# LSTM: VectorE computes one direction's low state part behind the other direction's block transpose and sum

**Profile.** How to read it: one execution, slowest core, us unless ns; L and a number is a source line. 1 busy time by engine, 2 the same in 40 slices (tenths; PEclk the granted TensorE clock), 3 DMA queues, 4 the chain that set the end, 5 groups by cost and what they waited for, 6 DMA issues and landing times. The chain is left out here.

```text
span 14431.2 us, 1227869 instructions
## 1 busy us (share of the span) xinstructions
PE 13334.1 (92%) x551472; PEld 9529.9 (66%) x551472; DVE 9440.2 (65%) x38430; ACT 6742.3 (47%) x26036; POOL 943.4 (7%) x4275
## 2 busy tenths in 40 slices
PE   7898699899898996999999999999999999999966
PEld 5566422322223224999999999999999999999932
DVE  4895597694893974666666666666666666666611
ACT  3223277284582771444444444444444444444411
POOL 0000000000000000111111111111111111111100
PEclk9999899999998998999999999999999999999988
DMA  0000000201102002000000000000000000000011
GB/s 4 17 19 5 18 7 11 70 2 55 25 2 68 13 11 76 10 12 10 12 10 9 10 10 12 10 12 10 11 8 10 12 10 12 10 12 8 6 37 38
DMA packets 248348, 253.38 MB, mean 18 GB/s; under 512 B 59856, under 2 KB 224192, under 8 KB 239808
## 3 DMA queue, kind: packets, MB, share of 16 engines
q1 hardware_dynamic: 235168, 218.51, 5.3%
q10 hardware_dynamic: 6144, 12.60, 0.6%
q0 software_dynamic: 6688, 17.84, 0.5%
HBM read 137.11 MB, written 84.97 MB: 15 GB/s over the span
## 5 line engine op out<-in xcount | busy, mean ns | idle before, releaser
L1465 PE MATMUL banks<-l_wh,l_state 128*16 128x128 f16 x524288 | 7985.2, 219 | 95.6 <-DVE l_state L1535 15.7
L1465 PEld LDWEIGHTS banks<-l_wh,l_state 128*16 128x16 f16 x524288 | 7309.1, 90 | 771.8 <-DVE l_state L1535 625.4
L1486 ACT ACTIVATE l_gates<-l_z 128x24 f32<-128x24 f32 x4096 | 913.2, 223 | 4083.7 <-DVE l_z L1524 4065.0
L1045 DVE TENSOR_REDUCE r_best<-banks 128x2 f32<-128x1024 f32 x2048 | 2398.3, 1217 | 50.8 <-PE banks L1038 28.5
L1258 ACT ACTIVATE t_probs<-banks 128x512 f32<-128x512 f32 x4096 | 2121.7, 603 | 398.4 <-PE banks L1209 392.6
L1535 DVE TENSOR_TENSOR l_state<-l_opened,l_squashed 128x16 f16<-128x16 f32 x4096 | 952.3, 232 | 1126.8 <-ACT l_squashed L1496 1126.8
L1529 DVE TENSOR_TENSOR l_kept<-l_gates,l_cell 128x8 f32<-128x8 f32 x4096 | 686.1, 168 | 1219.7 <-ACT l_gates L1486 1219.3
L1209 PE MATMUL banks<-g_qs,g_ks 49*128 49x512 f16 x4096 | 1251.1, 393 | 51.6 <-ACT t_probs L1258 34.6
L1522 DVE STREAM_TRANSPOSE l_turned<-banks 128x128 f32<-128x128 f32 x4096 | 1278.4, 312 | 15.2 <-PE banks L1465 15.2
L1568 POOL COPY l_past<-l_h 128x8 f32 x4096 | 809.4, 198 | 7208.7 <-DVE l_state L1540 7208.7
L1491 ACT ACTIVATE l_opened<-l_gates,l_held 128x8 f32<-128x8 f32 x4096 | 1231.3, 301 | 0.0
(11 more groups left out here) (262 smaller groups left out, 7858.0 us busy)
## 6 DMA issues: line engine op xcount, KB each, us to landing
projections<-p_stage SPq DMA_DIRECT2D x128, 512.0 KB, 3.2
l_xin<-projections SPq DMA_DIRECT2D x1024, 64.0 KB
g_qs<-r_turned SPq DMA_DIRECT2D x1024, 0.2 KB
hidden_states<-l_past POOLq DMA_DIRECT2D x128, 128.0 KB, 3.3
b_past<-hidden_states SPq DMA_DIRECT2D x16, 1024.0 KB
m_weights<-in_L_ffn_w SPq DMA_DIRECT2D x192, 64.0 KB, 1.8
g_qs<-f_oT SPq DMA_DIRECT2D x96, 64.0 KB, 2.8
g_ks<-f_oT SPq DMA_DIRECT2D x96, 64.0 KB, 3.5
```

What stands on the lines that cost most here:

```text
L1045: return c.nc.vector.tensor_reduce(self.best[:, unit % 2, 2 * m:2 * m + 2], c.psum[:, 4 + 2 * (m % 2):6 + 2 * (m % 2), :], AX, ALU.max)
L1465: last = nc.tensor.matmul(c.psum[32 * j:32 * j + ROWS * HALVES, d, 0:COLS], state[:, d, kind, at:at + ROWS * HALVES], wh[:, part, d, e, k, ...
L1486: nc.scalar.activation(gates[:, d, 0:3 * UNITS], z[:, d, 0:3 * UNITS], ACT.Sigmoid, scale=1 / PRODUCT).then_inc(sems["gated"][d], 1)
```

**Old kernel.**

- time, median of 3 (lowest to highest): 14434.32 us (14426.45 to 14454.19)
- profiled execution's own time, its span: 14432.84 us, 14431.2 us
- TensorE: matmuls, weight loads busy: 13334.1 us (92%), 9529.9 us (66%)
- VectorE, ScalarE, GpSimd busy: 9440.2 us (65%), 6742.3 us (47%), 943.4 us (7%)
- first and last block transpose of the LSTM (L1522) begin: 5650.9 us, 13718.8 us
- TensorE clock granted from 8000 to 13000 us: 1.00

**Computes.**

```python
def _lstm_dir(x, Wi, Wh, b):
    def step(carry, xt):
        h, c = carry
        zg = xt @ Wi + h @ Wh + b
        i, f, g, o = jnp.split(zg, 4, axis=-1)
        c = jax.nn.sigmoid(f) * c + jax.nn.sigmoid(i) * jnp.tanh(g)
        h = jax.nn.sigmoid(o) * jnp.tanh(c)
        return ((h, c), h)
    _, hs = lax.scan(step, (h0, h0), jnp.swapaxes(x, 0, 1))
    return jnp.swapaxes(hs, 0, 1)
...
hf = _lstm_dir(h, wif, whf, bf)
hb = _lstm_dir(h[:, ::-1], wibk, whbk, bbk)[:, ::-1]
```

**Patch.** The last product of `finish`, which makes the low part and reports `state_made`, becomes a function of its own, `rest`. VectorE calls it for direction 0 behind `turn(1)`, and for direction 1 behind the next `turn(0)`. No instruction is added or removed, and no size is changed.

```diff
                     nc.vector.tensor_tensor(h[:, d, :], opened[:, d, :], squashed[:, d, :], ALU.mult).then_inc(dve_step[d], 1)
+
+                def rest(d, s):
                     dve.wait_ge(dve_step[d], s * OWN + 4)
                     nc.vector.tensor_tensor(columns(d, 1)[:, 1, :, :], units(h[:, d, :]), columns(d, 0)[:, 1, :, :],
                                             ALU.subtract).then_inc(sems["state_made"][d], 1)
...
                         finish(0, s)
                         turn(1, s)
+                        rest(0, s)
                         finish(1, s)
                         if not (last and u == STEPS - 1):
                             turn(0, r * STEPS + (u + 1))
+                        rest(1, s)
```

**After the run.** Change in run time: -0.5%.

| | before | changed |
|---|---|---|
| median of 6 runs (lowest to highest) | 14430.39 us (14400.86 to 14454.19) | 14344.7 us (14335.94 to 14377.1) |
| ratio, 95% interval | | 0.995 (0.9936 to 0.9965) |
| profiled execution: span | 14431.2 us | 14374.6 us |
| first to last high part of the LSTM (L1535) | 8052.1 us | 7993.5 us |
| so one turn (4095 distances) | 1.966 us | 1.952 us |

A forecast was written before the change was run, and what follows sets the result against it. VectorE's and ScalarE's serial loop, not TensorE, was taken to bound the LSTM; moving the low part frees 0.19 us a turn, z caps the gain at 0.05 to 0.07: 0.065 x 4096 = 266 us, giving 14,170 us, range 14,000 to 14,340.

The forecast's parts named there:

- What bounds the stage before: LSTM stage: VectorE and ScalarE walk one serial loop, not TensorE; its loads stood still 771.8 us, 0.19 us a turn.
- The cap by z: LSTM, one direction's loop through TensorE: 3.81 us for two turns, 1.905 a turn, so 0.05 to 0.07 us of 0.19 kept.
- the third: Last load to transpose in one direction's loop: a matmul of 219 ns and about 0.04 us to hand over, an estimate.
- the 266 forecast: Gain forecast for the LSTM stage: 0.065 us a turn x 4096 turns = 266 us.
- The fourth term: Transpose to next high part in one direction's loop: 1.57 us (9004.68 to 9006.25).
- The late low part costs nothing here: LSTM: half of the loads, 0.89 us, runs ahead of its use; ready about 0.75 us after the high part.
- the way to a slower kernel that the forecast named: Transpose waits for z, low part behind it, TensorE stalls halfway every turn; 0.03 us a turn more, 14,560 us; slower 0.05.

**Why the forecast had the right way and too large a size.**

**The main cause.** VectorE and ScalarE walk through the turns of both directions one after the other; each direction for itself is a loop from its high part through TensorE's product, which is called z here, and the block transpose to its next high part. Moving the low part off the walk did free its place, and the walk was what bounded the LSTM before; but the loop of one direction, as measured after the change, is only 0.7% shorter than the walk (3.903 against 3.932 us for two turns), so the transpose ran into it at once. The changed kernel showed this: the transpose's waits for TensorE rose from 15.2 to 520.8 us in all, and it began 0.325 us behind the last weight load in both directions, in nine turns of ten within 3 ns. Taking 16 of the 128 matmuls from each turn changed the old order by next to nothing (a turn 1.966 to 1.965 us) and the new one by 0.113 us a turn (14344.7 to 13894.78 us). With 32 fewer, a turn of the new order fell to 1.749 us: the place of the low part was worth 0.217 us a turn, some 890 us, had z been ready. As it was, a turn went from 1.966 to 1.952 us.

**What bounds the stage before: right.** The forecast said that VectorE and ScalarE walk one serial loop and that TensorE waits for them. With 16 of 128 matmuls left out of the old order the turn stayed at 1.965 us, and the idle time before TensorE's loads rose from 771.8 to 1686.5 us.

**The cap by z: right in kind, too low in size.** The forecast held that z must be ready and that this caps the gain, and so it was. It added the loop of one direction up to 3.81 us for two turns; measured in the changed kernel it was 3.903 us. Direction 0's terms, in us:

| term | forecast | measured |
|---|---|---|
| high part to first load | 0.29 | 0.286 |
| first to last load | 1.69 | 1.693 |
| last load to transpose | 0.26 (219 ns of a matmul, 0.04 handed over) | 0.325 |
| transpose to next high part | 1.57 | 1.599 |

The step that failed is the third. A matmul of 219 ns was set in from the start of its weight load, and 0.04 us to hand over, an estimate that no row or run shows; in the trace the last matmul starts 54 ns after its load, and the transpose 52 ns after the matmul's end: 54 + 219 + 52 = 325 ns. The missing 0.066 us for two turns are 0.033 us a turn, some 135 us of the 266 forecast. The profile's end of a matmul is modelled, so what can be measured is only the distance from the start of the load to the start of the reader that waits. The Trainium skill (Perfetto Trace Analysis, Tensor Engine Instruction) states that this end is estimated and that the write's acknowledgement and the semaphore's way come behind it. The trace agrees, with 52 ns from that end to the transpose.

**The fourth term mixed one turn with an average.** The 1.57 us came from one turn, while the 1.97 us it was set against was an average with the turns that carry loop branches. Direction 0's own average before was 1.590 us: 0.020 us for two turns, some 40 us. Another 9 ns, some 20 us, are new: the first product behind the gates takes 187 ns instead of 168 where GpSimd's copy runs beside it, and the next one 158 instead of 167. With the low part placed between transpose and sum, where the copy runs earlier, 7 of the 9 ns came back. And the average of a turn before was 1.966 us, not 1.97: 16 us. That brings the 266 us down to about 55. The traces show 58.6 us in this stage, and at equal granted clock of the whole run the runs lie 61 us apart; the medians lie 86 us apart, with an interval of some 51 to 92.

**A check that was at hand.** In the kernel before, the transpose began on average 0.347 us behind the last load in direction 0 and 0.388 us in direction 1. Against the 0.325 us that z needs this leaves direction 0, the tighter of the two, 0.022 us for two turns, 0.011 us a turn, some 45 us. That is what the cap could give if nothing else changed. The 58.6 us of the traces are made up of this 0.022 us, of 0.014 us by which the first load came sooner behind the high part, for a reason that no run shows, of 0.002 us in the loads, and of the new 0.009 us, which go off. The mean of both directions, 0.042 us, would give 86 us; that the medians lie just so far apart is chance. The least distance that the old trace shows, 0.322 us in its lowest twentieth, would have told the third term.

**The late low part costs nothing here: right in the outcome, and in direction 1 by luck.** The forecast had the low part ready 0.75 us after the high part; in the changed kernel it ends 0.88 us after it in direction 0 and 1.15 us in direction 1, while TensorE, where nothing holds it, begins the half that needs it after 1.13 us. So it did stall TensorE halfway through direction 1's products, 0.109 us between two loads instead of 0.045, which the forecast had not expected; but direction 1 had that time to spare: it needs 1.576 us from transpose to high part where direction 0, which sets the pace, needs 1.599. With the low part started 0.22 us earlier, between transpose and sum, the stall was gone, and the kernel took 14340.05 us, against 14344.7; the 16 us between the two traces are about what direction 0 gained by the copy that no longer meets its product. So the way to a slower kernel that the forecast named, TensorE halted in the middle of every turn, did begin, but not where it counts.

**What to carry to other kernels.**

Where two streams alternate between two groups of engines there are two bounds, the serial walk of the shared engine over both and the closed loop of one stream through all engines. Work taken out of the walk pays in full only until the loop binds, so work out both, each from averages over the same turns, before pricing the change. The slack that counts is how long the consumer's input had been ready: read it from the start of the producer's last load to the start of the consumer, against the shortest such distance in the trace, not from idle time or from a modelled end. Read it for each stream by itself, as the tighter one sets the pace.

**What the runs showed of the hardware.**

- Leaving out matmuls did not disturb TensorE's clock in this stage: with 16 and with 32 of 128 left out of the changed kernel the granted clock stayed at 1.00, that is 2.4 GHz, from 8000 to 12000 us, though the loads stood still 0.29 and 0.42 us a turn (1171.8 and 1719.2 us in 4096 turns). The stretch with 32 left out, its busy times of TensorE's matmuls and loads, VectorE, ScalarE and GpSimd, the granted clock, DMA share and GB/s:

```profile
8000.00:12000.00 4000.00, 3469.65 (x219584) 3054.53 (x219576) 2784.69 (x18297) 2132.10 (x11437) 511.63 (x2359) 1.00 0.04 12
```

- GpSimd's copy of 128x8 and VectorE's product of two SBUF tiles, begun within 0.01 us of each other, disturb each other little. The timeline of the changed kernel, and the page's rows of this product before and after:

```profile
9004.69 0.20 POOL L1572 COPY l_past<-l_h 128x8 f32 x1 [1.87 <-DVE l_state L1542]
9004.70 0.20 DVE L1529 TENSOR_TENSOR l_kept<-l_gates,l_cell 128x8 f32<-128x8 f32 x1 [0.18 <-ACT l_gates L1486]
```

```profile
L1529 DVE TENSOR_TENSOR l_kept<-l_gates,l_cell 128x8 f32<-128x8 f32 x4096 | 686.1, 168 | 1219.7 <-ACT l_gates L1486 1219.3
L1529 DVE TENSOR_TENSOR l_kept<-l_gates,l_cell 128x8 f32<-128x8 f32 x4096 | 765.2, 187 | 786.9 <-ACT l_gates L1486 786.4
```

The product has a mean of 187 ns here and 168 ns before, where the copy fell elsewhere; with the low part between transpose and sum, where the copy ran some 0.26 us ahead of the product, it was back at 167 ns. The Trainium skill (SBUF — State Buffer, SBUF: two separate sides) states that a VectorE instruction with two SBUF inputs and a GpSimd instruction that reads SBUF contend for a shared port pair, and that the one that starts later is blocked for the whole of the other. The trace agrees that they contend, but shows 0.02 us where a block for the copy's 0.20 us would be ten times that; spans on GpSimd are rough, so the overlap itself may be shorter than the rows show.
